# The causal mask of narrow score units: by a TensorE matmul or by a VectorE addition in PSUM

**Trace summary.** One profiled execution on the slowest core, in us unless ns is written; L12 is line 12 of the kernel. 1 busy time (PEld: TensorE's weight loads), 2 busy tenths in 40 slices (PEclk: granted clock), 3 DMA queues, 4 the chain that ended last, 5 costly groups with the idle time before them and its releaser, 6 DMA issues.

```text
span 444.6 us, 9434 instructions
## 1 busy us (share of the span) xinstructions
PE 409.7 (92%) x2943; PEld 239.4 (54%) x2963; DVE 325.9 (73%) x1191; ACT 266.2 (60%) x609; POOL 142.9 (32%) x237
## 2 busy tenths in 40 slices
PE   6679899989999999999979999999989999999983
PEld 3344433444443544454533443443766879999952
DVE  5856898898787887889794788635677675555636
ACT  3633657657576767576655457786766665555651
POOL 2430450010010020105484233504078585333520
PEclk9979999999999999999998699999999999999998
DMA  5534231034040210300300000195011233310135
GB/s 151 152 114 127 67 71 42 0 109 143 1 111 1 57 55 0 103 9 0 92 21 18 14 20 26 36 343 118 12 44 55 73 92 97 79 37 25 37 134 175
DMA packets 28820, 31.78 MB, mean 71 GB/s; under 512 B 4851, under 2 KB 23387, under 8 KB 28267
## 3 DMA queue, kind: packets, MB, share of 16 engines
q1 hardware_dynamic: 26067, 26.12, 21.0%
q0 software_dynamic: 2272, 4.67, 3.1%
q10 hardware_dynamic: 432, 0.39, 0.3%
HBM read 21.04 MB, written 9.85 MB: 70 GB/s over the span
## 4 chain that ended last, share of the span: by engine, by line
PE 69%; DVE 14%; issue 6%; DMA 4%; ACT 3%; POOL 2%; SPq 1%; DVEq 0%; ACTq 0%; POOLq 0%
PE oacc L1682 15%; PE mx L1629 12%; PE sc L1660 11%; PE sc L1815 6%; PE oacc L1830 6%; DVE masked L1240 3%; DVE mxp L1244 3%; PE mx L1782 2%; PE sc L1837 2%; PE mx L1691 2%; PE sc L1665 2%; ACT osb L905 2%; POOL slot_rows L736 2%; PE mx L1771 1%; DMA parts<-token_results 1%
## 5 line engine op out<-in xcount | busy, mean ns | idle before, releaser
L896 ACT ACTIVATE pr<-sc 128x512 f32<-128x512 f32 (+1 forms) x296 | 154.0, 579 | 90.6 <-PE sc L1665 48.6
L1629 PE MATMUL mx<-S 72*128 72x512 bf16 (+3 forms) x384 | 113.3, 333 | 12.6 <-DMA S<-q_parts 5.1
L1240 DVE CUSTOM_DVE_ANT_0 masked<-mx,later 128x128 f32<-128x128 f32 (+3 forms) x256 | 111.6, 486 | 16.7 <-PE mx L1629 15.7
L1660 PE MATMUL sc<-S 75*128 75x512 bf16 (+3 forms) x373 | 109.0, 331 | 0.1
L1244 DVE TENSOR_REDUCE mxp<-mx 128x1 f32<-128x512 f32 x128 | 82.5, 684 | 22.5 <-PE mx L1629 22.1
L1682 PE MATMUL oacc<-pr,vb 128*32 128x512 f32 (+3 forms) x768 | 76.7, 508 | 0.3
L1629 PEld LDWEIGHTS mx<-S 72*128 72x128 bf16 x384 | 34.9, 99 | 49.8 <-DVE mxp L1240 13.7
L1660 PEld LDWEIGHTS sc<-S 75*128 75x128 bf16 x373 | 34.8, 98 | 48.1 <-issue 23.1
L960 ACT ACTIVATE pr<-sc,bcur 128x128 f32<-128x128 f32 x156 | 44.6, 369 | 26.6 <-PE sc L1815 26.5
L742 POOL DMA_INDIRECT token_results<-S,xrow x39 | 39.1, 1003 | 47.9 <-DVE S L1381 44.2
L656 POOL CAST neg<-negm 128x16 bf16<-128x16 f32 x16 | 3.2, 198 | 137.5 <-DVE negm L1253 137.5
(11 more groups left out here) (289 smaller groups left out, 487.2 us busy)
## 6 DMA issues: line engine op xcount, KB each, us to landing
S<-q_parts SPq DMA_DIRECT2D x48, 96.0 KB
S<-k_parts SPq DMA_DIRECT2D x21, 192.0 KB
xrow<-slot_rows SPq DMA_DIRECT2D x39, 64.5 KB, 1.9
S<-in_we SPq DMA_DIRECT2D x1, 2048.0 KB, 8.6
S<-in_we SPq DMA_DIRECT2D x4, 512.0 KB, 9.9
parts<-token_results SPq DMA_DIRECT2D x4, 512.0 KB, 5.5
x_sb<-in_x SPq DMA_DIRECT2D x4, 256.0 KB, 4.3
out_y<-attn SPq DMA_DIRECT2D x4, 256.0 KB, 2.3
```

The source lines that it names most:

```text
L896: act.activation(pr[:, group % NBUF, h:h + n, at:at + w], src, ACT.Exp, scale=float(DK) ** -0.5).then_inc(s["exp_done"], 1)
L1240: ins = dve.tensor_tensor_reduce(masked[:, d % 2, w * m:w * m + w], unit[a][:, w * m:w * m + w], later[:, HALF - w:HALF], 1.0, LOWEST, ALU ...
L1629: ins = pe.matmul(dst[:, w * m:w * m + w], S3[0:CROSS, r3, 1, q:q + P], S3[0:CROSS, r3, 0, kk:kk + w], start=(m == 0), stop=True, skip_gro ...
L1660: ins = pe.matmul(dst[:, w * m:w * m + w], S3[0:CROSS + 3, r3, 0, kk:kk + P], S3[0:CROSS + 3, r3, 1, q:q + w], start=(m == 0), stop=True, ...
```

**Timings so far.**

| | before |
|---|---|
| median of 3 runs | 446.33 us |
| profiled execution | 446.33 us |
| its span in the profile | 444.6 us |
| TensorE matmul busy | 409.7 us (92%) |
| VectorE busy | 325.9 us (73%) |
| ScalarE busy | 266.2 us (60%) |
| mean granted TensorE clock | 0.978 |

**Computes.**

```python
scores = jnp.einsum('bqhd,bkhd->bhqk', Q, K) / math.sqrt(D_K)
causal = jnp.tril(jnp.ones((Sx, Sx), dtype=bool))
scores = jnp.where(causal, scores, -jnp.inf)
attn = jax.nn.softmax(scores, axis=-1)
out = jnp.einsum('bhqk,bkhd->bqhd', attn, V).reshape(Bx, Sx, N_HEADS * D_K)
```

**Change tried.** In tasks 1 to 6 (counted from 0) the score units on the diagonal that hold two or four heads, six per task, are masked by VectorE. TensorE leaves out the mask matmul there. VectorE adds `after` to the first 128 columns of each head, in place in PSUM, once the score unit is ready, and ScalarE waits for that addition. In VectorE's order the addition stands two ring units (units that use a bank of the `mx` ring or its like) ahead of the score unit's place.

```diff
+BLOT_LEAD = 2
+def before_last(order, n):
+    at = len(order)
+    while n:
+        at -= 1
+        n -= order[at][0] not in NOT_IN_RING
+    return at
...
     for g in range(tasks * NU):
+        if masked_by_dve(g // NU, g % NU):
+            order.insert(before_last(order, BLOT_LEAD), ("blot", g // NU, g % NU))
         order.append(("score", g // NU, g % NU))
...
+def masked_by_dve(t, k):
+    return 1 <= t <= 6 and SCORE[k][6] and SCORE[k][3] > 1
...
-                act.wait_ge(s["score_ready"], g + 1)
+                if masked_by_dve(t, k):
+                    act.wait_ge(s["blot_done"], BLOTTED.index((t, k)) + 1)
+                else:
+                    act.wait_ge(s["score_ready"], g + 1)
...
+            def blot(t, k):
+                _, _, _, n, _, w, _ = SCORE[k]
+                g = NU * t + k
+                dve.wait_ge(s["score_ready"], g + 1)
+                corner = score_bank(g)[:, 0:n * w].rearrange("p (h n) -> p h n", h=n)[:, :, 0:P]
+                dve.tensor_tensor(corner, corner, after[:, 0:n, :], ALU.add).then_inc(s["blot_done"], 1)
...
-                if diagonal:
+                if diagonal and not masked_by_dve(t, k):
                     ins = pe.matmul(dst[:, 0:n * w].rearrange("p (h n) -> p h n", h=n)[:, :, 0:P], identb[:, :],
                                     after[:, 0:n, :], start=False, stop=True, skip_group_check=True)
```

More of the change, by code:

```diff
@@ L100 @@
 FIRST_LIST = (3, 5, 7, 9)
-NOT_IN_RING = ("score", "weigh", "xturn", "begin", "first", "head", "tail", "root", "pick", "list", "odds")
+BLOT_LEAD = 2
+NOT_IN_RING = ("score", "blot", "weigh", "xturn", "begin", "first", "head", "tail", "root", "pick", "list", "odds")
 SEND_LAG, SEND_EVERY = 3, 4
@@ L234, in adaln_layer @@
     FREED = {x: n + 1 for units in (BY_ACT, BY_DVE) for n, x in enumerate(units)}
+    BLOTTED = [(t, k) for t in range(T) for k in range(NU) if masked_by_dve(t, k)]
     DIAGONAL = [(t, k) for t in range(T) for k in range(NM) if MAXU[k][6]]
@@ L396, in adaln_layer @@
             var_ready std_ready xn_ready xT_ready hT_ready qk_ready hi_ready r1_ready mid_ready lo_ready
-            v_ready v_done aux_ready aux_free negm_ready neg3_ready score_ready exp_done
+            v_ready v_done aux_ready aux_free negm_ready neg3_ready score_ready blot_done exp_done
             vb_ready pv_done o_done var2_ready
@@ L1458, in _ @@
                     tile_list(t, k)
+                elif kind == "blot":
+                    blot(t, k)
                 elif kind == "score" and t == T - 1 and k in FIRST_LIST:
```

**Estimate beforehand.** The prediction took TensorE to set the pace of the attention tasks, with VectorE nearly as busy. It summed 446.3 - 5.3 (mask matmuls removed) + 7.3 (TensorE waiting for banks) = 448.3 us, range 441.5 to 455.

**After the run.** Slower: a run takes 4.5% more time than it did.

| | before | after |
|---|---|---|
| median, all runs beside each other | 445.33 us (10 runs) | 465.66 us (10 runs) |
| profiled execution | 446.33 us | 465.48 us |
| its span | 444.6 us | 462.1 us |
| TensorE matmul busy | 409.7 us (92%) | 416.0 us (90%) |
| VectorE busy | 325.9 us (73%) | 341.7 us (74%) |

The ratio of after to before is 1.0448, 95% interval 1.0427 to 1.0469: slower by 4.5%, about 20 us, where 448.3 us were forecast and 455 us was the upper end. Some executions of a kernel come out a few per cent longer at a lower clock; ratios, intervals and ranges leave them out, and only the medians of all runs hold them.

What follows compares the result with a forecast made beforehand.

Steps and rivals of the forecast that it cites:

- 5.3 us leave TensorE, nearly all on the path: Attention tasks 1 to 6: removing 36 mask matmuls saves TensorE 24 x 0.11 + 12 x 0.22 = 5.3 us.
- VectorE's 18.3 us: VectorE's added work: 24 additions of 256 columns at 0.42 us and 12 of 512 at 0.684 us, 3.0 us per task.
- VectorE near 28.2 of 30 us: VectorE's forecast busy time per 30 us of attention with the additions, called tighter than TensorE.
- 60% of it absorbed: Share of the additions' 18.3 us taken as absorbed; the other 40%, 7.3 us, returns as TensorE waiting for banks.
- The idle time that was to absorb them, 24.5 us: VectorE's idle time ahead of two kinds of row, 19.6 + 4.9 us in 220; additions would eat most of it.
- The order: VectorE, strictly in order, waits for the score unit with two max units ready behind it; no size of its own.
- the 7.3 us: The 40% of VectorE's 18.3 us of additions forecast to come back as TensorE waiting for banks.

**Why the prediction was wrong.**

The direction was right, the size was not: 448.3 us forecast, range to 455, and about 465 us measured, 4.5% above before. The main cause is VectorE's time in short stretches of three additions, two in each of six tasks: there its row maxima already set TensorE's pace before the change, one of 512 columns every 0.61 us without a gap. (Such a stretch is where the score units of two and four heads stand in a task; the undisturbed task is a task of each kernel that runs at full clock from its start to its end, measured from one of ScalarE's copies to the same copy a task later.) With an addition between every two, three steps take 3.28 us instead of 1.83, and the undisturbed task takes 31.53 us instead of 29.65, which is 11.3 us over six tasks. With the additions, waits and order kept and only the maximum behind each addition cut to 64 columns, the task took 29.63 us. The cut gives VectorE back 0.46 us beside each addition (0.15 us to the next instruction instead of 0.61), by estimate 2.8 us per task. That undoes the whole loss of the undisturbed task and shows that the loss reaches TensorE through VectorE's pace; a part of that pace is VectorE standing for the score units, as the run with an addition of one column shows below. About 4.5 us more are TensorE's clock. The whole kernel with the cut maxima still took 1.0232 times the time before (1.0138 to 1.0326): in its profile two tasks in a long stretch of low clock lose 8.2 us, and the other five together lose nothing.

Point by point:

- **"5.3 us leave TensorE, nearly all on the path": too large.** With the mask matmuls left out and nothing put in their place the task was 0.41 us shorter, 2.5 us for six tasks, and the whole kernel was not measurably faster (ratio 1.0032, 0.9993 to 1.0071). In these stretches TensorE stood 0.28 us instead of 0.17 ahead of a max unit. The chain of waits named TensorE's matmuls there, but with the 0.17 us waits for VectorE between them TensorE had little to gain.
- **VectorE's 18.3 us: right.** Measured 18.6. The Trainium skill, "VectorE: DVE Perf Modes", section "The TRN2 errata", gives (N + 151) / 0.96 ns for an fp32 `tensor_tensor` addition of N columns and 691 ns measured at 512. Worked out from it, 256 columns are an estimated 424 ns and one column 158. The traces agree, with 694, 430 and 165 ns. The comparison drawn from the 18.3 us was wrong, though: VectorE near 28.2 of 30 us was called tighter than TensorE, which was busy 29.5 and by the same sum lost only 0.9 of them. An average over 30 us did not show which engine was tight where the additions stand.
- **"60% of it absorbed": the step that failed most.** That share was taken without a row behind it. Against the kernel with neither mask the additions cost 31.53 - 29.24 = 2.29 us per task, of 4 x 0.430 + 2 x 0.694 = 3.11 us of VectorE time: 74% reached the path where 40% were taken, 13.7 us instead of 7.3. The idle time that was to absorb them, 24.5 us, was read over a stretch of 220 us. It lay elsewhere: in the kernel before VectorE is idle 1.27 us ahead of the maxima behind one weighing (the matmuls of the exponentials by the values), and not at all in the narrow stretch that follows. That three banks are too few for TensorE to run far enough ahead and bring the two together is likely, but no run changed their number.
- **The order, named but not priced by itself.** That VectorE, in order, waits for the score unit with maxima ready behind it stood in the prediction only as a part of the 7.3 us. Two units ahead of the score unit's place is the wrong side: the additions come before the maxima that free TensorE's banks. At the score unit's own place the task takes 30.58 us, 0.95 less: of three additions one falls beside the weighing and one just behind it. The totals of that run are too far apart to confirm it (457.5 and 463.8 us). The bare hand-over, an addition of one column, costs 1.16 us per task over none, 0.19 us for each of six, so that half of the 2.29 us does not depend on the width. In one narrow stretch of it VectorE lost 0.62 us, half in the additions' own steps and half standing between a maximum and an addition.
- **The clock, missing from the sum.** TensorE stood 0.28, 0.80 and 0.49 us ahead of three max units in one narrow stretch, and the weighing behind them ran at the 1.2 GHz level, 3.20 us instead of 1.71; behind the same three waits one task earlier it took 1.71, so they do not bring the clock down every time. The mean granted clock of the kernel fell from 0.978 to 0.965. With two idle matmuls in each of these gaps the clock was 0.987, the undisturbed task was unchanged at 31.53 us, and attention as a whole took 4.5 us less than in the changed kernel. The Trainium skill, "TensorE: Matmul & The Clock Gate", Part 1, has it that "the default state is throttled, and activity releases the throttle"; that agrees with this pair of runs.

The sum that the runs give, for attention: -2.5 + 13.7 + 4.5 = 15.7 us, against 16.2 us between the traces of before and after. Another 1.3 us of the 17.5 between the spans arise ahead of that part and are not explained, nor is what the times of about 20 us apart hold beyond the spans. Not settled either: how the bare hand-over divides over a whole task, and why the clock stays low in some runs for much of the stretch from 90 to 120 us.

**What to carry to other kernels.**

Before work moves from a busy engine to one with idle time, look in the timeline at the very instructions beside which it will stand: if the receiving engine goes back to back there, its idle time elsewhere may not help (here 74% of the moved time reached the path). If the giving engine already waits for the receiving one in that place, even by 0.17 us at a time, little of what is taken off it is gained (here 0.41 of 0.88 us per task). And on TensorE price the new waits twice: once for their length, once for the clock behind them.

**What the runs showed of the hardware.**

- Masked maxima of 512 columns last 0.68 us each but start every 0.61 us when nothing stands between them. An addition of one column between them lasts 165 ns; six of them made a task at full clock 1.16 us longer, 0.19 us each.
- TensorE's clock was found low behind short waits, but not each time: after waits of 0.28, 0.80 and 0.49 us within 3 us, with matmuls between them, the next 16 matmuls took 3.20 us instead of 1.71 in two tasks of the changed kernel and 1.71 in another. With 36 pairs of idle matmuls of 512 columns the undisturbed task was as long as without (31.53 us), and the mean granted clock was 0.987 instead of 0.965.
